# First attention: eight batches written out, and work of the last heads moved to where two batches meet

**Trace summary.** How to read it: one execution, slowest core, us unless ns; L and a number is a source line. 1 busy time by engine, 2 the same in 40 slices (tenths; PEclk the granted TensorE clock), 3 DMA queues, 4 the chain that set the end, 5 groups by cost and what they waited for, 6 DMA issues and landing times. The chain is left out here.

```text
span 2719.9 us, 46185 instructions
## 1 busy us (share of the span) xinstructions
PE 2455.8 (90%) x15736; PEld 2135.3 (79%) x15736; DVE 1932.5 (71%) x4694; ACT 1291.8 (47%) x2873; POOL 330.5 (12%) x301
## 2 busy tenths in 40 slices
PE   5999999999999999999995999965999999759997
PEld 3898989989989899898994787853776677548886
DVE  4777767677777777767776777745777766359997
ACT  2555555555555555555553333314555444245552
POOL 4700000000000000000001332322222231110000
PEclk7999999999999999999997999986999999869999
DMA  4412112111121121111112101121010000021111
GB/s 137 145 47 72 47 47 79 46 50 68 46 80 46 47 74 52 72 46 47 70 41 80 34 26 50 42 64 43 29 43 33 30 30 19 18 95 34 51 36 43
DMA packets 82861, 146.68 MB, mean 54 GB/s; under 512 B 6288, under 2 KB 60064, under 8 KB 82096
## 3 DMA queue, kind: packets, MB, share of 16 engines
q1 hardware_dynamic: 80176, 136.76, 14.1%
q0 software_dynamic: 2560, 8.39, 1.0%
HBM read 61.15 MB, written 16.88 MB: 29 GB/s over the span
## 5 line engine op out<-in xcount | busy, mean ns | idle before, releaser
L595 ACT ACTIVATE att_probs<-att_probs,att_neg_top 128x128 f32<-128x128 f32 (+3 forms) x512 | 283.7, 555 | 300.7 <-DVE att_neg_top L685 297.5
L685 DVE CUSTOM_DVE_ANT_0 att_probs<-att_work,keep_causal 128x128 f32<-128x128 f32 (+3 forms) x512 | 229.4, 488 | 111.6 <-PE att_work L66 82.5
L64 PE MATMUL att_proj<-att_hTh,att_staged 128*128 128x512 f32 x512 | 200.7, 392 | 8.5 <-DVE att_hTl L71 7.3
L71 DVE TENSOR_TENSOR att_probs_tl<-att_work,att_probs_th 128x384 fp32r<-128x384 f32 (+1 forms) x384 | 206.1, 592 | 0.8 <-ACT att_probs_th L607 0.8
L66 PE MATMUL att_proj<-att_hTh,att_staged 128*128 128x512 f32 x512 | 201.2, 393 | 0.0
L65 PE MATMUL att_proj<-att_hTl,att_staged 128*128 128x512 f32 x512 | 200.9, 392 | 0.0
L575 ACT ACTIVATE att_qkTh<-att_proj 128x512 fp32r<-128x512 f32 x256 | 148.4, 587 | 86.0 <-PE att_proj L66 86.0
L486 PE MATMUL att_work<-keep_ident,att_probs 128*128 128x128 f32 x1280 | 164.7, 276 | 22.5 <-DVE att_probs L693 22.5
L607 ACT ACTIVATE att_probs_th<-att_work 128x384 fp32r<-128x384 f32 (+1 forms) x384 | 174.1, 533 | 15.6 <-PE att_work L486 15.5
L64 PE MATMUL att_work<-att_qkTh 128*128 128x128 f32 (+3 forms) x512 | 166.1, 324 | 14.0 <-DVE att_qkTl L71 11.8
L71 DVE TENSOR_TENSOR att_qkTl<-att_proj,att_qkTh 128x512 fp32r<-128x512 f32 x256 | 164.9, 682 | 18.2 <-ACT att_qkTh L575 18.2
(11 more groups left out here) (350 smaller groups left out, 7255.3 us busy)
## 6 DMA issues: line engine op xcount, KB each, us to landing
att_staged<-att_w_qk SPq DMA_DIRECT2D x128, 512.0 KB, 2.9
att_x_in<-in_x_dram SPq DMA_DIRECT2D x8, 512.0 KB, 5.3
att_raw<-in_wqk_dram POOLq DMA_DIRECT2D x16, 256.0 KB, 3.4
att_x_res<-in_x_dram SPq DMA_DIRECT2D x8, 512.0 KB, 4.7
x<-att_raw SPq DMA_DIRECT2D x8, 512.0 KB, 3.2
moe_x<-x SPq DMA_DIRECT2D x8, 512.0 KB, 5.0
moe_residual<-x SPq DMA_DIRECT2D x8, 512.0 KB, 4.6
x<-moe_y SPq DMA_DIRECT2D x8, 512.0 KB, 3.3
```

The costliest lines, as they stand in the source:

```text
L64: nc.tensor.matmul(out, still[0], moving[0], start=start, stop=False, **kw)
L71: return nc.vector.tensor_tensor(out, whole, high.bitcast(F32), ALU.subtract)
L595: nc.scalar.activation(row, row, ACT.Exp, bias=neg_top[:, i:i + 1], scale=-1.0, accum_out=total[:, i:i + 1]).then_inc(exp_done.sem, 1)
L685: nc.vector.tensor_tensor_reduce(out=probs[:, off[i]:off[i + 1]], in0=work[:, bank, col:col + n], in1=keep["causal"][:, S - n:S], scale=-s ...
```

**Starting point.**

| what | before |
|---|---|
| time, median of 3 runs | 2724.63 us (2723.43 to 2725.63) |
| the profiled execution | 2721.51 us, span 2719.9 us |
| TensorE matmul busy, whole span | 2455.8 us (90%) |
| VectorE busy, whole span | 1932.5 us (71%) |
| ScalarE busy, whole span | 1291.8 us (47%) |
| from 217 to 392 us (one batch's time, from one join of batches to the next) | TensorE busy 171.14 of 175 us, VectorE 127.89, ScalarE 97.04 |

**Computes.**

```python
# h: layer norm of x, scaled and shifted per batch
q = jnp.einsum('bsd,hed->bhse', x, W_Q)
k = jnp.einsum('bsd,hed->bhse', x, W_K)
v = jnp.einsum('bsd,hed->bhse', x, W_V)
scores = jnp.einsum('bhse,bhme->bhsm', q, k) * scale
scores = jnp.where(causal, jnp.float32(-1000000000.0), scores)
pattern = jax.nn.softmax(scores, axis=-1)
z = jnp.einsum('bhsm,bhme->bhse', pattern, v)
out = jnp.einsum('bhse,hde->bsd', z, W_O)
...
x = x + ga * out
```

**Change tried.** The loop over batches becomes eight written-out batches on every engine. In TensorE's program, in the last pair of a batch the output projection of head `a` = 0 stands before the transposes of the probabilities and no longer after the V projection. The value product of a batch's last head is moved from the first pair of the next batch to right behind the next batch's first QK projection; in the place that it left stands an output projection that came two steps later. ScalarE modulates and VectorE halves the next batch's tokens before, no longer after, they halve the value product of head 14; both halve the last head's value product at the end of its own batch. Nothing that is computed is added or left out.

```diff
--- before.py
+++ after.py
@@ -329,10 +329,8 @@
 
         def batches(eng, batch):
 
-            batch(0, True)
-            with eng.Fori(1, B - 1) as b:
-                batch(b, True)
-            batch(B - 1, False)
+            for b in range(B):
+                batch(b, b + 1 < B)
 
         def pairs(eng, pair, b, more):
 
@@ -377,10 +375,8 @@
                     stage_weights(b, p)
 
             sp.dma_start(x_in[:], tokens(io["x"], 0)).then_inc(x_loaded.sem, 16)
-            batch(0, True, False)
-            with sp.Fori(1, B - 1) as b:
-                batch(b, False, False)
-            batch(B - 1, False, True)
+            for b in range(B):
+                batch(b, b == 0, b == B - 1)
             sp.wait_ge(y_done.sem, y_done.done(B - 1))
             sp.dma_start(tokens(io["x1"], B - 1), y).then_inc(y_stored.sem, 16)
             sp.wait_ge(y_stored.sem, y_stored.done(B - 1))
@@ -527,22 +523,25 @@
                         transpose_x()
                     elif place != "last":
                         project_qk(r + 1, 0, r)
-                    if not (start and a == 0):
+                    if not (first and a == 0):
                         times_v(g - 1, r - 1 + a, 1 - a)
+                    if first and a == 0 and not start:
+
+                        project_out(g - 2, 0, NH - 2, False)
+                    if place in ("next", "last") and a == 0:
+                        project_out(g - 2, a, p * 2 + a - 2, False)
                     transpose_probs(g)
                     if a == 0 and not start:
                         project_v(r, p, False)
-                    if first and not start:
-
-                        out = project_out(g - 2, a, NH - 2 + a, False)
-                        if a == 1:
-                            out.then_inc(o_done.sem, 1)
+                    if first:
+                        if a == 1 and not start:
+                            project_out(g - 2, 1, NH - 1, False).then_inc(o_done.sem, 1)
                     elif place == "second" and a == 0:
                         if not (isinstance(b, int) and b == 0):
 
                             pe.wait_ge(o_used.sem, o_used.after(b - 1, 1))
                         project_out(g - 2, a, 0, True)
-                    elif not first:
+                    elif place not in ("next", "last") or a == 1:
                         project_out(g - 2, a, p * 2 + a - 2, False)
 
             def batch(b, more):
@@ -550,6 +549,7 @@
                 if more:
                     pe.wait_ge(ht_ready.sem, ht_ready.done(b + 1))
                     project_qk((b + 1) * PAIRS, 0)
+                    times_v(b * NH + NH - 1, b * PAIRS + PAIRS - 1, 1)
                 else:
                     project_out(b * NH + NH - 2, 0, NH - 2, False)
                     times_v(b * NH + NH - 1, b * PAIRS + PAIRS - 1, 1)
@@ -598,10 +598,10 @@
                         v_halves(r)
                     if not (place in ("next", "last") and a == 1):
                         qk_halves(g + 1)
-                    if not (start and a == 0):
-                        z_halves(g - 1, 1 - a)
                     if place == "next" and a == 1:
                         modulate(b + 1)
+                    if not (place == "first" and a == 0):
+                        z_halves(g - 1, 1 - a)
                     for n, (bank, lo, hi) in enumerate(pt_groups):
                         act.wait_ge(pt_done.sem, pt_done.after(g, n + 1))
                         nc.scalar.activation(probs_t[0][:, lo:hi], work[:, bank, 0:hi - lo], ACT.Copy).then_inc(pt_high.sem, 1)
@@ -612,8 +612,7 @@
                 pairs(act, pair, b, more)
                 if more:
                     qk_halves((b + 1) * NH)
-                else:
-                    z_halves(b * NH + NH - 1, 1)
+                z_halves(b * NH + NH - 1, 1)
 
             modulate(0)
             qk_halves(0)
@@ -696,12 +695,12 @@
                         v_halves(r)
                     if not (place in ("next", "last") and a == 1):
                         qk_halves(g + 1)
-                    if not (start and a == 0):
+                    if place == "next" and a == 1:
+                        ht_halves(b + 1)
+                    if not (place == "first" and a == 0):
                         z_halves(g - 1, 1 - a)
                     if place == "second" and a == 0 and not (isinstance(b, int) and b == 0):
                         add_residual(b - 1)
-                    if place == "next" and a == 1:
-                        ht_halves(b + 1)
                     for n, (bank, lo, hi) in enumerate(pt_groups):
                         dve.wait_ge(pt_high.sem, pt_high.after(g, n + 1))
                         low(nc, probs_t[1][:, lo:hi], work[:, bank, 0:hi - lo], probs_t[0][:, lo:hi]).then_inc(pt_low.sem, 1)
@@ -732,8 +731,8 @@
                 pair(b, PAIRS - 1, "next" if more else "last")
                 if more:
                     qk_halves((b + 1) * NH)
-                else:
-                    z_halves(b * NH + NH - 1, 1)
+                z_halves(b * NH + NH - 1, 1)
+                if not more:
                     add_residual(b)
 
             moments(0)
```

**Forecast.** TensorE was taken as the bound, idling mostly where batches meet. Seven joins at about 3.1 us give 21.7 us, plus about 0.9 in the last batch: 22.6 us, so 2702 us, range 2691 to 2714.

**Outcome.** Faster: a run takes 1.1% less time than it did.

The changed kernel took 2695.22 us (median of 4 runs, 2693.41 to 2700.86) against 2725.13 us before on the same chip: ratio 0.9893, 95% interval 0.9876 to 0.9911, or 29.9 us by the medians. The profiled executions stand 28.0 us apart (spans 2691.9 and 2719.9 us).

A forecast was written before the change was run, and what follows sets the result against it.

The forecast's parts named there:

- The value product covers the wait for the first queries and keys (1.5 us a join): At each join, the value product's 1.86 us on TensorE covers the 1.5 us wait entirely, winning 1.5 us.
- An output projection can take the value product's old place, because VectorE has slack there: Probabilities there were ready 1.17 us early; an output projection 0.42 us shorter fits, though VectorE's halving costs up to 0.5 us.
- The output projection ahead of head 14's transposes wins about 0.9 us a join: A 1.44 us projection fills TensorE's 1.21 us wait; reductions queuing behind VectorE's V halves leave 0.9 us won.
- Halving the tokens earlier ends a wait of about 0.3 us: Before a batch's first QK projection, halving the tokens earlier should end a short wait of about 0.3 us.
- The last batch wins another 0.9 us: In the last batch, the moved output projection was to win about 0.9 us, beyond the seven joins.
- Writing the batches out counts for nothing: Written-out batches might change issue time; batch 0 was already written out at the first join, so nothing was counted.
- about 0.4 us a join: Later joins' waits average higher than the first's, so 2.7 us per join was raised to about 3.1 us.
- The sum of the waits at a join, 2.7 us without that 0.4: TensorE's gains at one join were summed to 2.7 us, before adding some more for later joins.
- The fear of stalls from more straight-line code: Fetching six more batches of code stalls engines, an assumed 5 us each, 30 us, ending at 2732 us; slower had chance 0.04.

**Why the prediction was right in its direction and short in its size.**

The main cause of the measured gain: at each of seven joins of batches TensorE now has work where it waited. Between kernels that both have the batches written out, the moves take an inner batch from 173.82 to 170.45 us, 3.37 us less. The second cause is that VectorE no longer stops at the jump back of the loop over batches. With VectorE's batches alone written out, an inner batch went from 175.13 to 173.98 us. That happens five times and gives 5.7 us; with all engines written out it is 1.31 us each time, 6.5 us in all. This split goes by the order: with the loop kept, the same moves won only 14 us, and writing the batches out on top of them won 15 (2710.08 to 2695.22 us).

- **The value product covers the wait for the first queries and keys (1.5 us a join): right.** The wait of 9.0 us over six joins is gone from the trace.
- **An output projection can take the value product's old place, because VectorE has slack there: right.** The probabilities' transposes there start without a wait (402.68 us), although VectorE halves the value product ahead of that softmax. The slack was 1.17 us and is now 0.56 us, so the halving took 0.61 us of it, a little more than the half microsecond allowed for.
- **The output projection ahead of head 14's transposes wins about 0.9 us a join: right, a little small.** With it put back, a batch took 1.16 us more, and the next wait shrank from 0.81 to 0.58 us. The prediction reckoned with such a part taken back, by about 0.3 us.
- **Halving the tokens earlier ends a wait of about 0.3 us: borne out by the trace.** The first QK projection of a batch waits no more. That order was not tried by itself.
- **The last batch wins another 0.9 us: wrong.** With the move undone there, its last wait was 1.46 us; with the move it is 1.70 us. The wait of 1.2 us stands only where VectorE normalises the next batch's tokens just ahead of the pair: at the second join of the changed kernel those operations fill 372.19 to 375.5 us, and the pair's first reduction follows at once. The last batch has no next one and had no such wait to fill.
- **Writing the batches out counts for nothing: wrong, and the step that made the forecast short.** The prediction argued that at the first join batch 0 was already written out and the gaps there were all named. But the first join goes into the loop and never jumps back. The jump stands first at the second join, where VectorE was idle for 3.73 us with no releaser and TensorE then waited 1.02 us for probabilities. The prediction saw that later joins waited longer, and put about 0.4 us a join on that with no row of such a join. So the waits that it laid this 0.4 us on were made by the step that it counted as nothing.
- **The sum of the waits at a join, 2.7 us without that 0.4: right for the waits, small for the time.** At the first join the waits that went add up to 2.8 us (1.21 + 1.50 + 0.30, less 0.24 by which the next wait grew), and the join won 3.48 us. TensorE's busy time fell too, by 0.9 us a batch in the inner batches; the prediction left this out.

So the forecast of 22.6 us was made of 7 x 3.1 + 0.9. The runs show, with the batches written out on both sides, about 7 x 3.4 = 23.8 us from the joins, about 6.5 us from the written-out batches and -0.2 us in the last batch: 30.1 us in the attention. The medians moved by 29.9 us. That 3.1 us a join came so close to 3.4 is in part luck: the 0.4 us in it stood for waits of the loop's edge, and the gain in busy time was not in it. The fear of stalls from more straight-line code was not borne out. The batches written out on all engines, with nothing moved, took 2720.58 us, about 4 us less than the kernel before on the same chip (2724.18 us).

The parts depend on each other. The moves with the loop kept took 2710.08 us, 14 us less than before; writing out alone won about 4 us by the times; together they won 29.9. While TensorE waited 1.5 us itself at the join, most of VectorE's stop of 3.7 us passed behind that wait and the slack of the softmax (1.28 us of waiting for TensorE's scores, which it has without the stop too, and 1.17 us of slack). Once the wait was filled and the value product's halves stood right before the jump, most of the stop came out: of 2.52 us at the second join only the 0.56 us of slack still hid, and TensorE waited 1.95 us (1.88 to 2.02 us over the five jumps). Behind four of these five waits it ran for a while at a lower granted clock (0.62 to 0.63 over 4 us), so that an inner batch took 3.64 us more than without the loop; where the clock stayed at 1.00 it took 2.11 us more.

What VectorE does in the stop is in part open. In each of the five stops of the kernel before, one packet of an instruction queue moved 1.6 us into the stop, just behind a 512 KB weight transfer that filled about the first 1.3 us, and VectorE went on 2.1 us later. With the moves made and the loop kept, the weight transfer was over before each stop, the packet moved 0.4 us into it, and VectorE again went on 2.1 to 2.2 us later. With VectorE alone written out that queue moved 48 packets in place of 64. One such packet also lies at the first join, where there is no stop. The Trainium skill, page "Runtime: NRT & Kernel Launch", section "Instruction fetch mechanics", says that a taken branch to code outside the pages at hand has to fetch them by DMA before execution goes on. The trace fits that. That the packet carries VectorE's instructions, and that the weight transfer held it back and so made the stop 3.7 us long and not 2.5, is read from these times and was not tried by itself.

**What to carry to other kernels.**

Where one engine is busy almost throughout, look at the joins of the outer loop, and look at a join behind the loop's jump back, not at the first one: idle time with no releaser there may be the loop's own cost, and writing out that engine's loop alone shows whether it is. Work with no hurry (here output projections and a value product) belongs in front of the instruction that waits, but check for every instance that the wait is there, since it may come from work that the last iteration lacks. Two such changes need not add up: a stop hidden behind a wait comes out when the wait is filled, so write out the loop and fill the waits together.

**What the runs showed that was not expected.**

- The edge of the loop over batches cost VectorE a stop of 3.68 to 3.73 us in the kernel before. The inner loop over pairs, whose body is one pair and not a whole batch, shows no such row in the same trace; its longest idle time put down to issue on VectorE is about 0.2 us. Whether the length of the body makes the difference was not tried.
- A wait of 1.96 us in a stretch where TensorE was otherwise busy was followed by a mean granted clock of 0.63 over 4 us at the third join, while 1.95 us at the second was followed by 1.00. What sets the two apart stays open. The lower clock raised the price of the loop's edge from 2.11 us in the batch that kept the full clock to 3.64 us on average in the four that didn't.
